# State space: the drive by ACT's scaled copies and TensorE's transposes, units of 1024, C by DMA, and a fold on GpSimd

**Trace summary.** One profiled execution on the slowest core, in us unless ns is written; L12 is line 12 of the kernel. 1 busy time (PEld: TensorE's weight loads), 2 busy tenths in 40 slices (PEclk: granted clock), 3 DMA queues, 4 the chain that ended last, 5 costly groups with the idle time before them and its releaser, 6 DMA issues. The chain is left out here.

```text
span 2274.8 us, 35130 instructions
## 1 busy us (share of the span) xinstructions
PE 1756.3 (77%) x11227; PEld 1084.4 (48%) x11330; DVE 1620.8 (71%) x2494; ACT 1142.6 (50%) x1855; POOL 971.4 (43%) x783
## 2 busy tenths in 40 slices
PE   6999999996587766585777877777776988688887
PEld 5777777774355555573222332332324666333332
DVE  3555555554999962664989988898895996555555
ACT  4555555553678763003665565565543765223332
POOL 1222222222366764001656656666564665022233
PEclk9999999998578767796989899898897998799999
DMA  3000000000000000000000000000001100000000
GB/s 121 16 10 9 14 14 14 9 15 11 6 11 8 12 7 14 10 18 9 1 5 0 5 5 0 5 5 5 0 5 45 33 34 15 0 5 9 5 9 9
DMA packets 26086, 30.00 MB, mean 13 GB/s; under 512 B 4807, under 2 KB 17556, under 8 KB 25876
## 3 DMA queue, kind: packets, MB, share of 16 engines
q1 hardware_dynamic: 26004, 28.95, 3.8%
HBM read 14.26 MB, written 2.10 MB: 7 GB/s over the span
## 5 line engine op out<-in xcount | busy, mean ns | idle before, releaser
L1584 POOL TENSOR_TENSOR m_read<-m_state,m_c_wide 128x512 f32<-128x512 f32 x256 | 362.4, 1416 | 240.4 <-DVE m_state L1833 226.0
L1833 DVE TENSOR_TENSOR_SCAN m_state<-m_decay,psum 128x512 f32<-128x512 f32 x256 | 312.2, 1220 | 12.4 <-issue 0.5
L1638 PE MATMUL psum<-m_read,w_ident 128*128 128x512 f32 x512 | 293.1, 661 | 24.6 <-POOL m_read L1584 18.0
L218 POOL TENSOR_TENSOR probs<-probs,row_inv 128x512 f32<-128x512 f32 x128 | 130.3, 1039 | 386.5 <-DVE row_inv L426 386.5
L415 DVE TENSOR_REDUCE row_max<-psum 128x4 f32<-128x512 f32 x128 | 87.8, 686 | 200.3 <-PE psum L264 200.1
L770 PE MATMUL psum<-w_ident,s_probs 128*77 128x128 f32 x1024 | 173.9, 315 | 42.7 <-POOL s_probs L652 31.3
L1826 DVE TENSOR_TENSOR psum<-psum,m_du 128x512 f32<-128x512 f32 x256 | 175.1, 684 | 42.0 <-PE psum L1627 40.2
L652 POOL TENSOR_TENSOR s_probs<-s_probs,s_row_inv 128x1232 f32<-128x1232 f32 x64 | 143.8, 2247 | 116.1 <-DVE s_row_inv L996 115.9
L1627 PE MATMUL psum<-m_parts,part_rows 128*128 128x512 bf16 x247 | 104.4, 428 | 100.1 <-DVE m_state L1833 99.1
L893 ACT ACTIVATE s_probsT<-psum 77x512 f32<-77x512 f32 x256 | 143.6, 588 | 75.3 <-PE psum L770 74.3
L770 PEld LDWEIGHTS psum<-w_ident,s_probs 128*77 128x77 f32 x1024 | 132.3, 169 | 95.6 <-issue 38.9
(11 more groups left out here) (248 smaller groups left out, 4167.1 us busy)
## 6 DMA issues: line engine op xcount, KB each, us to landing
x_all<-ys SPq DMA_DIRECT2D x40, 256.0 KB, 2.3
ctxTs<-in_ctxT SPq DMA_DIRECT2D x16, 154.0 KB, 2.2
xTs<-in_xT SPq DMA_DIRECT2D x8, 256.0 KB, 2.7
xs<-in_x SPq DMA_DIRECT2D x8, 256.0 KB, 2.7
s_xT<-xT_all SPq DMA_DIRECT2D x8, 256.0 KB, 3.4
out<-ys SPq DMA_DIRECT2D x8, 256.0 KB, 2.3
w_f_w<-in_f_w SPq DMA_DIRECT2D x3, 512.0 KB
s_mask_int<-in_mask SPq DMA_DIRECT2D x1, 1232.0 KB, 6.0
```

The source lines that it names most:

```text
L218: pool.tensor_tensor(probs[:, q % 4, :, :], probs[:, q % 4, :, :], row_inv[:, q % 4, :].unsqueeze(2).broadcast_to([P, 4, P]), ALU.mult).th ...
L1584: pool.tensor_tensor(read[:, m % RR, :], state[:, m % R, :], c_wide[:, n % RC, :], ALU.mult).then_inc(read_done, 1)
L1638: pe.matmul(sum_bank[t][:, :], c.w["ident"][:, :], read[:, m % RR, :], start=False, stop=(n == NS - 1)).then_inc(summed, 1)
L1833: dve.tensor_tensor_scan(state[:, m % R, :], decay[:, m % RD, :], drive_bank[m % 2][:, :], 0.0, ALU.mult, ALU.add).then_inc(scanned, 1)
```

**Old kernel.**

- measured time, median of 3: 2279.58 us
- profiled execution, its time and its span: 2276.59 us, 2274.8 us
- busy over the span: PE, VectorE, ACT, GpSimd: 1756.3, 1620.8, 1142.6, 971.4 us
- VectorE's scans, 256 (first start 1077.6, last 1703.6 us): 312.2 us, 1220 ns each
- VectorE's drive products, 256: 175.1 us, 684 ns each
- GpSimd's products with C, 256: 362.4 us, 1416 ns each; idle before them 240.4 us
- ACT's decays, 256: 169.4 us, 714 ns each
- ACT's C copies, 128: 76.6 us, 598 ns each
- granted TensorE clock, mean: 0.897 of full speed

**Task.**

```python
xz = jnp.einsum('bld,ed->bel', hidden_states, in_proj_w)
x, z = jnp.split(xz, 2, axis=1)
xp = jnp.pad(x, ((0, 0), (0, 0), (D_CONV - 1, 0)))
xc = jax.lax.conv_general_dilated(xp, conv_w, (1,), 'VALID', ..., feature_group_count=D_INNER)
x = jax.nn.silu(xc + conv_b[None, :, None])
x_dbl = jnp.einsum('bdl,kd->bkl', x, x_proj_w)
dt_in = x_dbl[:, :DT_RANK]
Bm = x_dbl[:, DT_RANK:DT_RANK + D_STATE]
Cm = x_dbl[:, DT_RANK + D_STATE:]
delta = jnp.einsum('brl,dr->bdl', dt_in, dt_proj_w)
delta = jax.nn.softplus(delta + dt_proj_b[None, :, None])
A = -jnp.exp(A_log)
dA = jnp.exp(jnp.einsum('bdl,dn->lbdn', delta, A))
dBu = jnp.einsum('bdl,bnl,bdl->lbdn', delta, Bm, x)
def step(h, inp):
    dA_t, dBu_t, c_t = inp
    h = dA_t * h + dBu_t
    y = jnp.einsum('bdn,bn->bd', h, c_t)
    return (h, y)
...
y = y + x * D[None, :, None]
y = y * jax.nn.silu(z)
return jnp.einsum('bdl,od->blo', y, out_proj_w)
```

**Change tried.** A unit is now one sequence, one half of the channels and eight states, laid end to end: 1024 columns, 16 units a group, in four blocks of four units. The drive is no longer made by VectorE: delta*u is transposed by TensorE, ACT copies it once per state with the B value of each token as the per-partition scale (64 copies of 256 elements a group), and TensorE transposes each copy (128 x 128) into PSUM, from where the scan reads it. ACT makes 64 decays of 254 elements a group instead of 32 of 508. C goes to DRAM and comes back by DMA, spread over the partitions (1 MB a block), so TensorE's C products, ACT's C copies and the splitting into bf16 parts are gone. GpSimd multiplies the states by C in place, and in every second unit adds four states to the other four. TensorE adds up eight terms of 128 columns for one unit and four for the next (the folded one). Two table loads of ACT's front are gone, since z is copied after the switch and both Silu steps stand together.

```diff
-    U = NS * TD
-    R, RD, RR, RC = 4, 8, 8, 4
-    BC = 2 * NS
+    U = 4 * G
+    NB = NS // 2
+    R = 4
...
-    decay, state = sb("m_decay", [P, RD, W]), sb("m_state", [P, R, W])
-    c_wide = sb("m_c_wide", [P, RC, W])
-    read = sb("m_read", [P, RR, W])
-    y = sb("m_y", [P, TD, W])
+    decay, state = sb("m_decay", [P, 2, TD, 2, NB, P]), sb("m_state", [P, R, NB, P])
+    c_wide = sb("m_c_wide", [P, 4, NB, 2 * P])
+    c_dram = nc.dram_tensor("m_c_scratch", (NS, W), F32, kind="Internal").ap()
...
+    def parts_of(k):
+        return k // 4, k // 2 % 2, k % 2
+    def pair(block):
+        return slice(2 * (block // 2), 2 * (block // 2) + 2)
+    def states(block):
+        return slice(NB * (block % 2), NB * (block % 2) + NB)
+    def sums(k):
+        block, j, t = parts_of(k)
+        return sum_bank[block // 2][:, (2 * t + j) * P:(2 * t + j + 1) * P]
+    def folded(k):
+        return k % 2 == 1
+    def drive_banks(k):
+        return c.psum[:, 2 * (k % 2):2 * (k % 2) + 2, :]
...
+            def store_c(h):
+                sp.wait_ge(ring_free, number(h, "dbc") + 2)
+                sp.dma_start(c_dram[:, :], dbc[CROW:CROW + NS, :]).then_inc(c_stored, 16)
+            def load_c(g, block, former):
+                if block == 0:
+                    sp.wait_ge(c_stored, (g + 2) * 16)
+                    sp.sem_inc(c_seen, 1)
+                if former:
+                    sp.wait_ge(read_done, g * U + (4 * block + 4 - U + R))
+                sp.dma_start(c_wide[:, block, :, :],
+                             c_dram[states(block), block // 2 * 2 * P:(block // 2 + 1) * 2 * P].partition_broadcast(P))\
+                    .then_inc(c_loaded[block], 16)
+            def front(h):
+                store_c(h)
+                for block in range(3):
+                    load_c(h, block, False)
+            def group(g, h, tail):
+                load_c(g, 3, tail is not None)
+                if h is not None:
+                    store_c(h)
+                if tail is not None:
+                    store_x(c, sp, tail)
+                if h is not None:
+                    for block in range(3):
+                        load_c(h, block, True)
...
+            def read_unit(g, k):
+                block, j, t = parts_of(k)
+                pool.wait_ge(scanned, g * U + (k + 1 + SCAN_CREDIT))
+                if k % 4 == 0:
+                    pool.wait_ge(c_loaded[block], (g + 1) * 16)
+                last = pool.tensor_tensor(state[:, k % R, :, :], state[:, k % R, :, :],
+                                          c_wide[:, block, :, j * P:(j + 1) * P], ALU.mult)
+                if folded(k):
+                    pool.drain()
+                    last = pool.tensor_tensor(state[:, k % R, 0:4, :], state[:, k % R, 0:4, :], state[:, k % R, 4:8, :], ALU.add)
+                last.then_inc(read_done, 1)
...
             def group(g, h, tail):
-                for m in range(U):
-                    n = m // TD
-                    pool.wait_ge(scanned, g * U + (m + 1 + RD))
-                    pool.wait_ge(c_copied, g * NS + (n + 2))
-                    pool.wait_ge(summed, g * U + (m + 1))
-                    pool.tensor_tensor(read[:, m % RR, :], state[:, m % R, :], c_wide[:, n % RC, :], ALU.mult).then_inc(read_done, 1)
...
+            def turn_du(h, p, former):
+                pe.wait_ge(du_done, h + 1)
+                if p == 0:
+                    pe.wait_ge(bT_copied, h + 1)
+                else:
+                    pe.wait_ge(duT_copied, h * 2 + 1)
+                    if former:
+                        pe.wait_ge(product_done, h * (U // 2))
+                for j in range(2):
                     for t in range(TD):
-                        entry(h, f"in{t}", [(P, c.w["m_in"][:, t * P:(t + 1) * P], columns_of(c, h))])
+                        at = (2 * p + j) * P
+                        last = pe.transpose(late_bank[:, (TD * j + t) * P:(TD * j + t + 1) * P], du[:, t, at:at + P],
+                                            c.w["ident"][:, :])
+                last.then_inc(duT_turned, 1)
...
+            def drive(g, k):
+                t = k % 2
+                pe.wait_ge(scanned, g * U + (k - 1 + SCAN_CREDIT))
+                pe.wait_ge(product_done, g * (U // 2) + (k // 2 + 1))
+                for n in range(NB):
+                    last = pe.transpose(drive_banks(k)[:, n // 4, n % 4 * P:(n % 4 + 1) * P],
+                                        product[:, k // 2 % 2, n, t, :], c.w["ident"][:, :])
+                last.then_inc(drive_done, 1)
...
+            def sum_state(g, k):
+                pe.wait_ge(read_done, g * U + (k + 1 + R))
+                terms = 4 if folded(k) else NB
+                for n in range(terms):
+                    last = pe.matmul(sums(k), c.w["ident"][:, :], state[:, k % R, n, :],
+                                     start=False, stop=(k % 8 == 7 and n == terms - 1))
+                last.then_inc(summed, 1)
...
+                for k in range(U):
+                    if k + 1 < U:
+                        drive(g, k + 1)
+                    elif h is not None:
+                        drive(h, 0)
+                    if k >= 2:
+                        sum_state(g, k - 2)
+                    elif tail is not None:
+                        sum_state(tail, U - 2 + k)
...
+            def decays(g, block, which):
+                act.wait_ge(delta_done, g + 1)
+                act.wait_ge(scanned, g * U + (4 * block - 4 + SCAN_CREDIT))
+                for i in which:
+                    t, n = i // NB, i % NB
+                    at = states(block).start + n
+                    act.activation(decay[:, block % 2, t, :, n, 1:], by_sequence(delta[:, t, :])[:, pair(block), 1:],
+                                   ACT.Exp, scale=minus_a[:, t, at:at + 1]).then_inc(decay_done, 1)
+            def products(g, q, which, former):
+                block, j = q // 2, 2 * (q // 4) + q % 2
+                if former:
+                    act.wait_ge(drive_done, g * U + (2 * q - 2 + DRIVE_CREDIT))
+                act.wait_ge(duT_copied, g * 2 + (block // 2 + 1))
+                for n in which:
+                    at = states(block).start + n
+                    last = act.activation(product[:, q % 2, n, :, :], duT[:, j, :, :], ACT.Copy, scale=bT[:, j, at:at + 1])
+                if n == NB - 1:
+                    last.then_inc(product_done, 1)
+            def take_b(h, former):
+                act.wait_ge(bT_copied, h + 1)
+                if former:
+                    act.wait_ge(product_done, h * (U // 2))
+                act.activation(bT[:, :, :], bT_next[:, :, :], ACT.Copy).then_inc(bT_taken, 1)
+                act.wait_ge(bT_taken, h + 1)
...
-                act.wait_ge(delta_done, g + 1)
-                for n in range(NS):
-                    if n >= 1:
-                        copy_c(g, n - 1)
-                    for t in range(TD):
-                        m = n * TD + t
-                        act.wait_ge(scanned, g * U + (m + 1))
-                        act.activation(by_sequence(decay[:, m % RD, :])[:, :, 1:], by_sequence(delta[:, t, :])[:, :, 1:], ACT.Exp,
-                                       scale=minus_a[:, t, n:n + 1]).then_inc(decay_done, 1)
-                    if n == 9 and tail is not None:
-                        tail_act(c, act, tail + n0, c.y_bank)
-                    if n == 6:
-                        act.wait_ge(summed, g * U + RR + 1)
-                        act.wait_ge(y_ready, g * TD + 2)
+                for k in range(U):
+                    which = (range(6), range(6, 11), range(11, 16), ())[k % 4]
+                    if k < 12 and which:
+                        decays(g, k // 4 + 1, which)
+                    if k < 14:
+                        products(g, k // 2 + 1, range(4 * (k % 2), 4 * (k % 2) + 4), k >= 2 or tail is not None)
...
+                    if k == 13 and h is not None:
+                        take_b(h, True)
+                    if k >= 14 and h is not None:
+                        products(h, 0, range(4 * (k % 2), 4 * (k % 2) + 4), True)
+                    if k >= 12 and which and h is not None:
+                        decays(h, 0, which)
...
-            def drive_unit(g, m):
-                dve.wait_ge(b_done, g * U + (m + 2))
-                dve.tensor_tensor(drive_bank[m % 2][:, :], drive_bank[m % 2][:, :], du[:, m % TD, :],
-                                  ALU.mult).then_inc(drive_done, 1)
-            def scan_unit(g, m):
-                dve.wait_ge(decay_done, g * U + (m + 2))
-                dve.wait_ge(drive_done, g * U + (m + 5))
-                dve.wait_ge(read_done, g * U + (m + 1 + R))
-                dve.tensor_tensor_scan(state[:, m % R, :], decay[:, m % RD, :], drive_bank[m % 2][:, :], 0.0,
+                dve.tensor_tensor(du[:, :, :], delta[:, :, :], u[:, :, :], ALU.mult).then_inc(du_done, 1)
+            def scan_unit(g, k):
```

(204 more changed lines are left out.)

128 lines of the change are left out of this document (57 added, 71 removed).

**Effect.** Slower: a run takes 4.0% more time than it did.

The kernel after the change takes 2371.51 us (median of 4 runs, 2367.48 to 2375.08), beside 2281.24 us for the kernel before on the same chip: ratio 1.0398, with a 95% interval of 1.0371 to 1.0424. It is slower by about 90 us. The profiled execution took 2373.57 us, its span is 2371.6 us, and the mean granted TensorE clock is 0.865 of full speed, against 0.897 before.

The account below looks back on a forecast made before the run. ACT was to be the limit at 64 us a group, TensorE near it; with 6 us of waits, 70 to 71 us in place of 78. Eight groups give back about 58 us: 2222 us, between 2178 and 2272.

Parts of the forecast that it names:

- The work: Busy time per state-space group: ACT 64 us, VectorE about 50, GpSimd at most 60, TensorE 58 to 65.
- the products that add up the states: On TensorE: 96 products of 128 columns a group at about 0.24 us each, 23 us.
- a transpose: On TensorE: 128 transposes a group at an estimated 0.15 to 0.20 us each, 19 to 26 us.
- The starting point: State-space stage before the change: one group's stretch of 78.0 us, with VectorE setting the pace at 70.4 us busy.
- the allowance for waits: ACT waits for VectorE's scans once per block, decay and product buffers being two deep: 6 us a group.
- its sentence on the other side: Transposes and weight loads don't overlap, TensorE waits in turn for GpSimd and ACT: 84 us a group, about 2330 us; slower 0.08.
- Two of its conditions: For the slower outcome on TensorE: transposes and weight loads don't overlap, and TensorE, in order, waits for GpSimd; no separate sizes.
- all eight groups' gain: State-space stage: eight groups give back about 58 us, all on the path, since the stages run one after the other.

**Why the prediction was wrong.**

The prediction was 2222 us, between 2178 and 2272; the changed kernel takes 2371.5 us, and the one before 2281.2.

**The work was sized well.** ACT was to become the busiest engine with 64 us a group, counting 0.40 us for each of its 128 short activations. It has 65.6 us, and one decay or copy takes 0.42 us of its time (213.1 us for 512 decays, 215.2 for 512 copies; each lasts 0.50 us and overlaps the next). VectorE was to fall from 70 to 50 us and has 55; GpSimd, at most 60, has 51; TensorE, 58 to 65, has 62. Within TensorE's sum the products that add up the states were undersized: 0.30 us each (231.1 us for 768) in place of 0.24; a transpose, estimated at 0.15 to 0.20 us, was busy 0.18 us (183.6 us for 1024). The starting point was a little low: the stretch of 78 us held 31 of a group's 32 scans, and a group took 80.1 us. On busy time alone the change does what it was meant to.

**The step that failed is the allowance for waits.** The prediction gave ACT 6 us a group, for VectorE's scans, on account of the two-deep buffers. ACT waits 25.2 us a group, and for the scans only 3.9 us in the seven groups that were summed. Work and waits together make the group 90.5 us, where the kernel before took 80.1.

**The main cause is TensorE's order of issue.** In each step TensorE issues first the transposes that make the next unit's drive, then a sum, then the matrix products for the next group's front. In every second step the drive needs copies that ACT makes in that same step. So TensorE stands before the drive until ACT has finished (194 us in the stage), while ACT, itself in order, needs the front's result next and stands until TensorE has gone through drive and sum: 5.8 us in one such step. Each of the two queues holds back what the other needs next, and so they stand in a circle. The front's products don't need the copies; they only stand behind them. With the four products for delta and z issued ahead of the drive, and nothing else changed, the kernel took 2307.1 us. With the drive issued last in every step it took 2262.3 us, 0.6% under the kernel before; ACT's waits fell to 8.1 us a group, near the 6 that were allowed, and the group to 74.4 us, with ACT's work unchanged. The order alone is worth 109 us by the medians, 104 by the ratios to the kernel before, and so more than the 90 us that the change lost.

The prediction had half of this circle in its sentence on the other side, TensorE waiting in order for ACT and GpSimd while its transposes and weight loads do not overlap; it priced that at 84 us a group and gave slower 0.08. The half that was missing is that ACT then waits for TensorE. What it missed could have been read from the diff: where a loop of one engine holds a wait for a second one's newest result, all that the second engine wants next and that stands behind this wait is delayed by it. Two of its conditions did not come: TensorE waited only 4.4 us for GpSimd before its sums, and weight loads and transposes did overlap (at 1400.25 us eight loads, 1.57 us in all, and eight transposes, 1.97 us, start together).

**The rival causes.** TensorE's rate is not the main limit: with the same instructions in another order a group took 74.4 us in place of 90.5, while TensorE's busy time fell by 5.5 us a group. But its time lies on the circle while the order is the wrong one: without GpSimd's fold, with TensorE's busy time up by 7.3 us a group (492.5 us in place of 441.2 in seven), the kernel took 2421.5 us, 50 more. That GpSimd's long operations stretch VectorE's is true and costs nothing here: with half of GpSimd's product left out the softplus difference on VectorE went from 3.21 to 2.13 us, and the kernel took 2371.8 us.

**A term that the sum left out.** The prediction took all eight groups' gain as won and charged nothing at the stage's ends. From the stage's first matrix product to its first scan there are now 46.8 us, where there were 29.8: sixteen decays (6.46 us), eight copies (3.28 us) and the transposes now precede the first scan, where two decays of 1.33 us together did before. The last scan starts 583.0 us before the end, in place of 571.2. Together that is 29 us, of the 97 us by which the profiled execution became longer; 66 lie between the first scan and the last. The first products of the stage, before and after, and the scans after (first and last start):

```profile
L1602 PE MATMUL psum<-xT_all,w_m_in x64: 592/592/1192, 1047.8 to 1585.3; 128*128 x48, 128*128 128x512 f32 x16
L1665 PE MATMUL psum<-xT_all,w_m_in x48: 592/594/1222, 1049.4 to 1707.4; 128*128 x36, 128*128 128x512 f32 x12
L1952 DVE TENSOR_TENSOR_SCAN m_state<-m_decay,psum x128: 2255/2286/2291, 1096.2 to 1788.6; 128x1024 f32<-128x1024 f32 x128
```

With the drive last the ends cost about as much, 27 us. It is why that kernel, whose scans lie 43 us closer together from first to last than before the change (582.6 us against 626.0), is only some 15 us faster.

**What stays open.** With the order put right TensorE's granted clock in the seven groups is 0.91, where it was 0.82, and TensorE stands before the drive for 59 us there in place of 172. How much of the 109 us came by way of the clock and how much by the waits themselves was not separated. An estimate bounds it: in these groups TensorE's busy time fell from 441.2 to 402.9 us, 5.5 us a group, while the group fell by 16.1; if all of this lay on the path, a third of the gain came by a faster TensorE and the rest by the waits.

**What to carry to other kernels.**

When work moves from one engine to another, sum up each engine's work, and then walk through each in-order queue and ask what stands behind every wait: an instruction that waits for another engine's newest result should come last in its step, behind all that the other engine needs from this one. Two engines that are each busy for 70% of a group can still make it over a third longer than either's work (90.5 us for 65.6 and 62) if their queues hold each other up in turn. Units that are larger, and more operations before the first of them, can lengthen the fill and the drain of the stage, which nothing hides; charge them.

**What the runs showed of the hardware.**

Short activations cost ACT a fixed part: back to back, one of 254 or 256 elements took 0.42 us, against 1.33 us for a pair of 508 elements (0.66 each), so halving the length saved a third of the time of each. The Trainium skill's page "VectorE: DVE Perf Modes", section "The TRN2 errata", gives ScalarE 224 cycles and one per element at 1.2 GHz from SBUF to SBUF, which is an estimate of 0.40 us for 256 elements; the trace agrees within 5%.

VectorE's operation for the norm's epsilon, four elements a partition, took 1.95 us when it met one of GpSimd's products. In the kernel after, the timeline of the two:

```profile
1395.02 2.35 POOL L1639 TENSOR_TENSOR m_state<-m_state,m_c_wide 128x1024 f32<-128x1024 f32 x1
1395.44 1.95 DVE L76 TENSOR_SCALAR var_eps<-meanvar 128x4 f32<-128x4 f32 x1
```

Both end at 1397.4 us: VectorE's operation ended only with GpSimd's instruction. The Trainium skill's page "SBUF — State Buffer", section "SBUF: two separate sides", says that the two share a pair of ports, which GpSimd, or VectorE in an operation that uses two ports or has two inputs in SBUF, takes for a whole instruction while the other blocks; the trace agrees, with 1.95 us here against 0.17 us in the kernel before. With GpSimd's product of half the length VectorE's softplus difference took 2.13 us in place of 3.21.

In the kernel after, eight transposes of 128 x 128 took 1.97 us where TensorE's granted clock was 0.50 of full speed, the lower of its two levels (1.2 and 2.4 GHz), and 1.04 to 1.09 us where it was 1.00. In one group (1385 to 1475 us) they ran at the lower level after waits of 2.94, 3.26, 4.26, 4.42 and 5.21 us, but at the full one after waits of 1.53 and 3.00 us, so the length of the last wait alone does not tell the level. The 1024 transposes together were busy 183.6 us in the kernel after and 152.3 us with the drive last: a TensorE that stands in such a circle pays for it twice, by the wait and by the slower transposes behind it.
